# Keys from stacked partitions, padding rows written early, and a pair's values moved half by GpSimd and half by DMA

## What was changed

- Keys of the slots: the 3 x 96 rows of the three products are laid into 128 + 128 + 32 rows. `a_hi`, `a_lo`, `ctxt_hi` and a new `ctxt_again` have all 128 partitions, their upper 32 filled by DMAs (`ctx_spread`, seven DMAs for each context block; ten once for the weights). A group is two matmuls of 128 rows per half (`keys_most`), and the last 32 rows of four groups come from `keys_left`, at four row positions, into four banks. VectorE splits the context before the end of the softmax.
- Values: `z_in` has two buffers. Of a pair's four quarters, two go over by DMA, and the two that keep their partitions are copied by GpSimd (`z_stay`, two copies of 64 x 1024), in its order behind the scatter of pair p-1.
- Padding: all rows of the table (a region of 2048 for each expert, and the spare tiles) are written near the start by nine DMAs, 9.1 MB, from the padding tile; the count after pair 12 and the eight DMAs behind it are gone.

```diff
-    REGION = T + P
+    REGION = T
     SPARE = TILES - NT
-    PADDED = NT - 3
-    PADS = NT - PADDED + 1
+    PADS = 5
+    CHUNKS = (E * NT + SPARE) // PADS
+    assert CHUNKS * PADS == E * NT + SPARE and CHUNKS % 3 == 0
...
-        z_in = z_all[:, 3, :, :, :]
+        x_in = sb("x_in", [P, NB, 4, D])
+        z_in = (z_all[:, 3, :, :, :], x_in[:, :, :, :].rearrange("p (a e) b d -> p a (e b) d", a=2))
...
-            for n in range(SPARE):
-                sp.dma_start(routed[E * REGION + P * n:E * REGION + P * (n + 1), :], pad_row[:, 0, :]
-                             ).then_inc(spare_ok, 16)
+            padded = routed.rearrange("(p c k) r -> p c (k r)", c=CHUNKS, k=PADS)
+            for n in range(0, CHUNKS, 3):
+                sp.dma_start(padded[:, n:n + 3, :],
+                             pad_row[:, :, :].rearrange("p k r -> p (k r)").unsqueeze(1).broadcast_to([P, 3, PADS * ROW])
+                             ).then_inc(pad_ok, 16)
 
...
-                    for h2 in range(2):
-                        sp.dma_start(z_all[L * h2:L * (h2 + 1), p % 3, b, :, :], z_in[L * b:L * (b + 1), h2, :, :]
-                                     ).then_inc(z_in_ok[p % 3], 16)
+                    h2 = 1 - b
+                    sp.dma_start(z_all[L * h2:L * (h2 + 1), p % 3, b, :, :], z_in[p % 2][L * b:L * (b + 1), h2, :, :]
+                                 ).then_inc(z_in_ok[p % 3], 16)
+
+            def ctx_spread(n):
+
+                q = n % 2
+                sp.wait_ge(ctxt_lo_ok, n + 1)
+                for to, of_ in ((ctxt_hi[C:P, q, :], ctxt_lo[0:THIRD, q, :]),
+                                (ctxt_again[0:C, q, :], ctxt_hi[0:C, q, :]),
+                                (ctxt_again[C:P, q, :], ctxt_lo[THIRD:2 * THIRD, q, :])):
+                    sp.dma_start(to.bitcast(F32), of_.bitcast(F32)).then_inc(ctx_more_ok[q], 16)
+                for r in range(4):
+                    sp.dma_start(ctxt_left[THIRD * r:THIRD * (r + 1), q, :].bitcast(F32),
+                                 ctxt_lo[2 * THIRD:C, q, :].bitcast(F32)).then_inc(ctx_more_ok[q], 16)
 
             ctx_load(2)
             ctx_load(3)
+            ctx_spread(1)
+            sp.wait_ge(a_hi_ok, 4)
+            sp.dma_start(a_hi[C:P, :, :, :].bitcast(F32), a_hi[0:THIRD, :, :, :].bitcast(F32)).then_inc(a_more_ok, 16)
+            sp.dma_start(a_lo[C:P, :, :, :].bitcast(F32), a_hi[THIRD:2 * THIRD, :, :, :].bitcast(F32)
+                         ).then_inc(a_more_ok, 16)
+            for r in range(4):
+                for c in range(2):
+                    sp.dma_start(a_left[THIRD * r:THIRD * (r + 1), :, c, :].bitcast(F32),
+                                 a_hi[2 * THIRD:C, c, r:HP:4, :].bitcast(F32)).then_inc(a_more_ok, 16)
             z_apart(1)
             for p in range(NT - 2):
+                if p % 2 == 0 and p // 2 + 2 < CB:
+                    ctx_spread(p // 2 + 2)
                 z_apart(p + 2)
                 if p % 2 == 0 and p // 2 + 4 < CB:
                     ctx_load(p // 2 + 4)
 
 
 
-            sp.wait_ge(pad_at_ok, 1)
-            for e in range(E):
-                at = sp.value_load(pad_at[0:1, e:e + 1], min_val=e * REGION, max_val=e * REGION + T + P - PADS * P)
-                sp.dma_start(routed[bass.ds(at, PADS * P), :].rearrange("(c p) r -> p c r", p=P), pad_row[:, :, :]
-                             ).then_inc(pad_ok, 16)
...
+            def z_stay(p):
+
+                pl.wait_ge(kz_ok, number[VALUES, p, 3] + 1)
+                wait(pl, o2_ps, p - 2)
+                if p == 1:
+                    pl.wait_ge(x1b_ok, NB)
+                else:
+                    pl.wait_ge(rs2_ok, p - 1)
+                if p >= 3:
+                    pl.wait_ge(scat_ok[p % 3], 16 * (p // 3))
+                for b in range(2):
+                    rows = slice(L * b, L * (b + 1))
+                    g.tensor_copy(z_all[rows, p % 3, b, :, :], z_in[p % 2][rows, b, :, :]).then_inc(z_stay_ok, 1)
+                    pl.wait_ge(z_stay_ok, 2 * p - 1 + b)
+
...
             def scatter(p):
 
-                if p == PADDED:
-                    pl.wait_ge(pad_ok, 16 * E)
+                if p == 0:
+                    pl.wait_ge(pad_ok, 16 * CHUNKS // 3)
...
+            z_stay(1)
             for p in range(NT - 1):
                 rstd(p)
                 if p >= 1:
                     scatter(p - 1)
+                if p + 2 < NT:
+                    z_stay(p + 2)
...
+            def keys_most(k):
+
+                o, q, g = bank_of(number[k]), k[1] % 2, k[2]
+                pe.wait_ge(ctx_more_ok[q], ctx_more(k[1]))
+                pe.wait_ge(kz_ok, was_of(number[k]) + 1)
+                for c in range(2):
+                    half = o[:, 256 * c:256 * (c + 1)]
+                    mm(half, a_hi[:, c, g, :], ctxt_hi[:, q, :], start=(c == 0), stop=False)
+                    mm(half, a_lo[:, c, g, :], ctxt_again[:, q, :], start=False, stop=False)
+
+            def keys_left(four):
+
+                q = four[0][1] % 2
+                for c in range(2):
+                    for r, k in enumerate(four):
+                        rows = slice(THIRD * r, THIRD * (r + 1))
+                        m = mm(bank_of(number[k])[:, 256 * c:256 * (c + 1)], a_left[rows, k[2] // 4, c, :],
+                               ctxt_left[rows, q, :], start=False, stop=(c == 1))
+                        if c == 1:
+                            m.then_inc(kz_ps, 1)
 
...
                     pe.wait_ge(z_in_ok[p % 3], z_total(p))
+                    pe.wait_ge(z_stay_ok, 2 * p)
...
                 prob_transposes(p)
-                for g in keys_of(p):
-                    group(number[g])
+                keys = keys_of(p)
+                for k in keys[:3]:
+                    keys_most(k)
                 if p >= 1:
                     ranks(p - 1)
+                if keys:
+                    keys_most(keys[3])
+                    keys_left(keys)
                 attend(p)
-                if p == PADDED:
-                    expert_counts(PADDED)
...
-                    if g == 0 and at >= 2:
-                        act.wait_ge(z_in_ok[(at - 1) % 3], z_total(at - 1))
-                    m = a(z_in[:, :, 2 * g:2 * g + 2, :], o.rearrange("p (a c d) -> p a c d", a=2, c=2), ACT.Copy)
+                    if at == 1:
+                        act.wait_ge(r1_ok, NB)
+                    elif g == 0 and at >= 3:
+                        act.wait_ge(z_in_ok[(at - 2) % 3], z_total(at - 2))
+                        act.wait_ge(z_stay_ok, 2 * (at - 2))
+                    m = a(z_in[at % 2][:, :, 2 * g:2 * g + 2, :], o.rearrange("p (a c d) -> p a c d", a=2, c=2), ACT.Copy)
...
-                if p == PADDED:
-                    read_ranks(p - 1)
-                softmax_end(p + 1)
                 if p % 2 == 0 and p // 2 + 2 < CB:
                     split_ctx(p // 2 + 2)
-                if p >= 1 and p != PADDED:
+                softmax_end(p + 1)
+                if p >= 1:
                     read_ranks(p - 1)
                 add_x1(p)
                 stats2(p)
-                if p == PADDED:
-                    dve.wait_ge(count_ps, 1)
-                    v.tensor_tensor(pad_at[:, :], rank_bank[0:1, :], region_base[0:1, :], ALU.add
-                                    ).then_inc(pad_at_ok, 1)
...
```

More of the change, by code:

```diff
@@ L86, in build_program @@
         x_hi, x_lo = (split[:, 2, :], split[:, 3, :]), (split[:, 4, :], split[:, 5, :])
-        b_lo = split[:, :, :].rearrange("p n k -> p (n k)")[0:C, 0:2 * HP * D].rearrange("p (a c d) -> p a c d", a=2, c=HP)
-        a_hi = sb("a_hi", [C, 2, HP, D], F32R)
-        a_lo = sb("a_lo", [C, 2, HP, D], F32R)
+        b_lo = split[:, :, :].rearrange("p n k -> p (n k)")[:, 0:2 * HP * D].rearrange("p (a c d) -> p a c d", a=2, c=HP)
+        a_hi = sb("a_hi", [P, 2, HP, D], F32R)
+        a_lo = sb("a_lo", [P, 2, HP, D], F32R)
+        a_left = split[:, 4, :].rearrange("p (a c d) -> p a c d", a=2, c=2)
         b_hi = sb("b_hi", [C, 2, HP, D], F32R)
@@ L111, in build_program @@
         ss_sb = kf[:, 7168:8192].rearrange("p (a t) -> p a t", a=2)
-        x_in = sb("x_in", [P, NB, 4, D])
         ssv = sb("ssv", [P, 4])
@@ L124, in build_program @@
         ctxt = keyt_in[0:C, :].rearrange("c (q t) -> c q t", q=2)
-        ctxt_hi = sb("ctxt_hi", [C, 2, 256], F32R)
+        ctxt_hi = sb("ctxt_hi", [P, 2, 256], F32R)
+        ctxt_again = sb("ctxt_again", [P, 2, 256], F32R)
+        ctxt_left = sb("ctxt_left", [P, 2, 256], F32R)
         ctxt_lo = sb("ctxt_lo", [C, 2, 256], F32R)
@@ L160, in build_program @@
         tl_skip = sb("tl_skip", [1, E])
-        past = sb("past", [1, TILES, E])
         past_n = sb("past_n", [1, TILES])
-        skip = sb("skip", [1, TILES, E])
         skip_n = sb("skip_n", [1, TILES])
@@ L166, in build_program @@
         row_of = sb("row_of", [1, TILES], I32)
-        pad_at = sb("pad_at", [1, E], I32)
         taken = [0]
@@ L196, in build_program @@
         ot = part(U, D)
```

(51 more changed lines are left out.)

## The computation

```python
# x (32, 64, 128), ctx (32, 64, 96); layernorm without weights after each block
def attn(x, K, V):                      # K, V: 512 x 128
    g = gelu(einsum('bld,sd->bls', x, K), approximate=False)
    return (g / norm(g, axis=-1) * sqrt(512)) @ V
def xattn(x, ctx, Wq, Wk, Wv, Wo, bo):  # 16 heads of 64, softmax over the 64 keys of the sequence
    q, k, v = heads(x @ Wq), heads(ctx @ Wk), heads(ctx @ Wv)
    return softmax(q @ k.T / 8) @ v @ Wo + bo
def ffn(x, W1, b1, W2, b2, Wr, br):     # 8 experts, hidden 512, the best one per token
    logits = x @ Wr + br
    e = argmax(logits); gate = softmax(logits)[e]
    return gate * (gelu(x @ W1[e] + b1[e], approximate=False) @ W2[e] + b2[e])
x = layernorm(x + attn(x, ...))
x = layernorm(x + xattn(x, ctx, ...))
x = layernorm(x + ffn(x, ...))
```

## Baseline

| | before |
|---|---|
| time, median of 3 (lowest to highest) | 300.71 us (299.99 to 301.44) |
| profiled execution | 300.56 us, span 298.5 us |
| PE, DVE, ACT, POOL busy | 91%, 69%, 55%, 29% |
| PE in the 40 slices of the span (tenths) | 8999999999999999999999999998790589999950 |
| PEclk in the same slices | 9999999999999999999999999999688599999995 |
| DMA moved | 32.53 MB, mean 109 GB/s |

### One profiled run, no edit

How to read it: one execution, slowest core, us unless ns; L and a number is a source line. 1 busy time by engine, 2 the same in 40 slices (tenths; PEclk the granted TensorE clock), 3 DMA queues, 4 the chain that set the end, 5 groups by cost and what they waited for, 6 DMA issues and landing times.

```text
span 298.5 us, 6685 instructions
## 1 busy us (share of the span) xinstructions
PE 270.7 (91%) x2144; PEld 222.2 (74%) x2146; DVE 207.1 (69%) x717; ACT 165.6 (55%) x397; POOL 85.2 (29%) x132
## 2 busy tenths in 40 slices
PE   8999999999999999999999999998790589999950
PEld 4699987697788788779778778875670259999950
DVE  2458996877678678677876877866732627889870
ACT  2885557885476467458538646733510336777730
POOL 4013734001202201210220220221111302889884
PEclk9999999999999999999999999999688599999995
DMA  3999400060652662463364265255385021222110
GB/s 99 362 404 409 88 2 2 0 143 0 156 125 53 148 141 57 119 143 80 94 144 102 57 152 127 54 124 114 88 234 147 27 45 32 74 56 68 48 34 7
DMA packets 17825, 32.53 MB, mean 109 GB/s; under 512 B 2669, under 2 KB 11759, under 8 KB 17536
## 3 DMA queue, kind: packets, MB, share of 16 engines
q1 hardware_dynamic: 16400, 29.72, 37.9%
q0 software_dynamic: 1248, 2.14, 2.3%
q10 hardware_dynamic: 144, 0.26, 0.4%
HBM read 11.61 MB, written 5.22 MB: 56 GB/s over the span
## 4 chain that ended last, share of the span: by engine, by line
PE 60%; POOL 11%; DMA 9%; issue 7%; SPq 5%; DVE 3%; ACT 3%; POOLq 1%; DVEq 0%; ACTq 0%
PE b L695 8%; PE b L665 8%; POOL out L511 6%; PE b L637 5%; PE b L572 5%; PE b L629 5%; PE b L630 5%; PE b L631 5%; POOL kp_all L520 4%; PE b L639 4%; PE b L638 4%; PE b L676 4%; DMA z_all<-z_all 4%; SPq L387 2%; SPq L402 2%
## 5 line engine op out<-in xcount | busy, mean ns | idle before, releaser
L875 ACT ACTIVATE z_all<-b 128x512 f32<-128x512 f32 x60 | 34.8, 597 | 61.4 <-DMA z_all<-z_all 36.2
L477 POOL TENSOR_TENSOR ve<-mv,eps 128x1 f32<-128x1 f32 x16 | 2.9, 183 | 139.7 <-DVE mv L1131 139.6
L629 PE MATMUL b<-ctxt_hi,a_hi 96*128 96x256 f32 x128 | 37.4, 292 | 0.2 <-DVE split L1068 0.2
L630 PE MATMUL b<-ctxt_lo,a_hi 96*128 96x256 f32 x128 | 36.1, 282 | 0.0
L631 PE MATMUL b<-ctxt_hi,a_lo 96*128 96x256 f32 x128 | 36.1, 282 | 0.0
L868 ACT ACTIVATE kp_all<-b 128x512 f32<-128x512 f32 x64 | 33.8, 624 | 0.6
L947 ACT ACTIVATE kp_all<-b,kp_all 128x128 f32<-128x128 f32 x92 | 26.3, 371 | 13.1 <-PE b L780 13.1
L695 PE MATMUL b<-z_all,pt_sb 128*64 128x128 f32 x512 | 33.1, 285 | 0.3 <-issue 0.2
L665 PE MATMUL b<-kp_all,x1t_all 128*64 128x512 f32 x128 | 30.3, 595 | 0.0
L695 PEld LDWEIGHTS b<-z_all,pt_sb 128*64 128x64 f32 x512 | 29.3, 142 | 1.3 <-issue 0.7
L637 PE MATMUL b<-b_hi,ctxt_hi 96*128 96x512 f32 x64 | 28.1, 440 | 0.0
(11 more groups left out here) (140 smaller groups left out, 584.2 us busy)
## 6 DMA issues: line engine op xcount, KB each, us to landing
z_all<-z_all SPq DMA_DIRECT2D x60, 256.0 KB, 4.5
ew_all<-in_experts SPq DMA_DIRECT2D x1, 2576.0 KB, 15.2
routed_rows<-pad_row SPq DMA_DIRECT2D x8, 264.0 KB, 3.6
w_all<-in_w SPq DMA_DIRECT2D x1, 2048.0 KB, 19.6
kp_all<-routed_rows SPq DMA_DIRECT2D x23, 66.0 KB, 1.9
x_in<-in_x SPq DMA_DIRECT2D x2, 512.0 KB, 6.2
x1t_all<-in_xt SPq DMA_DIRECT2D x3, 256.0 KB, 4.1
keyt_in<-in_ctxt SPq DMA_DIRECT2D x8, 96.0 KB, 5.3
```

What stands on the lines that cost most here:

```text
L629: mm(half, ah, ctxt_hi[:, q, :], start=True, stop=False)
L630: mm(half, ah, ctxt_lo[:, q, :], start=False, stop=False)
L875: m = a(z_in[:, :, 2 * g:2 * g + 2, :], o.rearrange("p (a c d) -> p a c d", a=2, c=2), ACT.Copy)
```

## Timing with the edit

Change in run time: -3.7%.

The changed kernel took 290.25 us (median of 4, 287.87 to 292.65) beside 300.35 us for the kernel before: the ratio is 0.9632, 95% interval 0.9561 to 0.9703. The ratio leaves out the fourth execution, 292.65 us, which ran in the slower state. The profiled execution took 289.62 us, its span is 287.9 us, 10.6 us under the 298.5 us of before.

A forecast was written before the change was run, and what follows sets the result against it. TensorE was taken to bound full slots, and waits for values and padding the stretch behind them. 300.7 - 14 (behind the slots) - 4.5 (in the slots) = 282.2, called 282 us; range 273 to 292 us.

The forecast's parts named there:

- The slots are bound by TensorE: In a full slot: TensorE has no gap, busy for all of a 10 us window at full clock.
- 4.5 us for 13 slots: Keys in the slots: half of the 9 us that fewer matmul times would save over 13 slots.
- its 9 us: Keys in the slots: six matmul times of 0.12 us go, 0.7 us a slot, 9 us over 13 slots.
- the loop over VectorE, ScalarE and GpSimd: In the slots: it releases the next slot's transposes and may run close behind TensorE, so only 4.5 us were counted.
- The padding runs early, ahead of the slots: Near the start: the 9.1 MB of padding run early, ahead of the slots; no time was counted for them.
- Behind the slots 14 us go: Behind the last slots: the 5.25 us values wait and the padding wait up to 229.66 go, 14 us less.
- GpSimd's copies fit, as said: In the slots: two copies take at most 5.3 us a slot, where GpSimd has 8.2 of ten free.
- The strongest case for slower: Copies disturb VectorE, holding rstd up 1.2 us in each of 14 slots: 303 us; slower had chance 0.04.

## Review

### Why the time fell by ten us and not by eighteen

**The main cause.** The gain is the early padding and the second staging buffer, both behind the slots. The kernel before with only these two took 291.12 us, a ratio of 0.9636 (0.9597 to 0.9676) to its own before; the whole change has 0.9632 (0.9561 to 0.9703). Early padding alone gave 0.9805, the second buffer alone 0.9892. Stacked keys with GpSimd's copies and the spread DMAs (those that fill the upper partitions for the stacked keys) add nothing that can be measured: the spans are 287.9 us with them and 288.2 without. By the two intervals an effect of up to about 2.4 us either way could hide there (an estimate: 0.0071 and 0.0040 of 300 us, added as squares).

**Where the forecast and the spans part.** A saving of 18.5 us was forecast, 14 behind the slots and 4.5 in them; the span fell by 10.6. Below, rstd is GpSimd's reciprocal deviation behind each pair's attend; "the slots" are the 12 from rstd of pair 0 to rstd of pair 12, and "behind the slots" is from there to rstd of pair 15. Behind the slots 8.1 us went instead of 14, in the slots 5.6 us instead of 4.5, the start cost 2.65 us that the forecast had at nothing, and the end 0.4.

**"The slots are bound by TensorE" was right.** A window inside the slots shows TensorE busy 10.00 us of ten at clock 1.00 in both kernels, and the slot shrank from 10.67 us (both buffers, keys as before) to 10.25 us by what the keys lost. The prediction counted 4.5 us for 13 slots; over 12 slots the two traces differ by 5.0 us (128.02 us with the keys as before, 123.03 us with stacked ones). That 4.5 and 5.0 lie close is in part luck. The prediction had halved its 9 us in case the loop over VectorE, ScalarE and GpSimd ran close behind TensorE, and that loop never showed: TensorE was busy for 120.0 of the 120 us from 75 to 195. What reduced the saving from 0.72 to 0.42 us a slot was the price of the matmuls. The prediction had the eight shallow ones, four at a time, cost as much as two deep ones, 0.24 us; they took 0.44 us. And the deep one behind the two small rank matmuls, which now stand between the keys, took 0.22 instead of 0.12 us. The shallow ones do run together, for eight one after another would take 0.96 us at the 0.12 us of a deep one (an estimate). The Trainium skill ("TensorE: Matmul & The Clock Gate", "Why this matters for your kernels") says that matmuls of 32 rows at four row positions run concurrently and measured 3.07 times for four of 512 columns; here, at 256 columns, it is 0.96 / 0.44 = 2.2 times, so the concurrency agrees and the factor is smaller.

**"The padding runs early, ahead of the slots" missed the queue.** The bytes did land in time, but the nine padding DMAs and the spreads are issued by one queue. SP stood in the padding issues until 42.9 us (one of them 15.8 us long), and 19 further issues of 0.6 to 2.4 us brought the last spread for the weights to 61.3 us. TensorE waited 2.2 us for it and then ran slot 0's keys at 0.21 instead of 0.12 us a matmul, for the granted clock was 0.50 (the 1.2 GHz level) from 64.6 to 67.6 us; in the kernel before it was 1.00 all through 60 to 70 us. The first rstd came at 71.44 us, against 68.53 with the keys as before and no spreads: 2.9 of the 5.0 us that the stacked keys save were given back before slot 1. That the padding ahead of them is the cause was shown by issuing four of the nine padding DMAs behind those spreads: the last of these spreads was then issued by 51.1 us and the first rstd came at 67.93 us. The kernel still got slower, ratio 0.9807, a span 5.5 us longer than the changed kernel's. For one thing the spreads for slot 1 now waited behind the four, and TensorE waited 4.6 us for them, which makes 2.8 us net of the earlier start. The other 2.7 us were lost behind the slots at a low clock (below).

**"Behind the slots 14 us go" is the step that failed.** Both waits were there and went, but the size was not right. The prediction took rstd of the last pair from 231.3 to 217 us: it gave softmax, values and attend of the last pairs 11 us from 205.88 us on, an estimate that no row carried. Counted from the same point, 8.5 us behind rstd of pair 12, they took 15.8 us in the kernel with only the two buffers and the early padding, and 17.3 us in the changed kernel. Nor was the whole stretch in which padding DMAs were on their way open: in the kernel before, attend of pair 15 ran from 221.59 to 223.56 us and its moments were ready at 224.60, and this was in the timeline of that kernel:

```profile
221.59 1.97 PE L695 MATMUL b<-z_all,pt_sb 128*64 128x128 f32 x32 [0.24 <-issue]
...
224.42 0.18 DVE L1131 BATCH_NORM_AGGREGATE mv<-st 128x2 f32<-128x6 f32 x1
...
229.94 1.03 POOL L487 DMA_INDIRECT routed_rows<-row,posi  x1 [9.41 <-DMA routed_rows<-pad_row]
230.99 0.20 POOL L477 TENSOR_TENSOR ve<-mv,eps 128x1 f32<-128x1 f32 x1
```

The padding wait that could be won was 230.99 - 224.60 = 6.4 us, and early padding alone won 5.6 us of time. Before 224.60 there is a chain over ScalarE's exponentials, VectorE's softmax and moments, GpSimd and TensorE that the change leaves as it is. The second buffer shortened mainly one link of it, from rstd of pair 13 to rstd of pair 14, from 11.70 to 8.82 us with the padding early in both. Pairs 12 to 15 took 33.88 us before, 24.33 with both these changes, and 25.80 in the changed kernel, 8.1 us less than before. The 217 us were named before any slot gain was taken off, and the kernel reached 220.27 with all of its slot gain in it.

**TensorE's clock has a part in that stretch,** which the prediction had in no term. Attend of pair 14, with early padding alone and then with the second buffer too, and the windows from 212 to 217 us of the same two kernels (the number before the last two is the granted clock):

```profile
215.23 3.27 PE L692 MATMUL b<-z_all,pt_sb 128*64 128x128 f32 x32
212.40 1.97 PE L692 MATMUL b<-z_all,pt_sb 128*64 128x128 f32 x32 [0.32 <-ACT pt_sb L887]
```

```profile
212.00:217.00 5.00, 4.19 (x29) 4.08 (x31) 3.29 (x10) 3.88 (x10) 0.00 (x0) 0.50 0.46 91
212.00:217.00 5.00, 4.68 (x50) 3.36 (x48) 4.11 (x14) 1.91 (x6) 0.93 (x3) 1.00 0.85 191
```

With one buffer ScalarE waits until 211.35 us for the DMAs that empty it, TensorE has nothing from 210.9 to 212.7 us, and what follows runs at 0.50. So 1.3 of the 2.9 us by which this link got shorter are attend, at full clock instead of mostly half. How the rest divides between the shorter wait and the clock was not tested. The clock was 1.00 from 200 to 220 us in the kernel with only the two buffers' change, and 0.50 from 212 to 216 us in the kernel before. In the changed kernel it fell too, to 0.50 from 208.0 to 211.2 us, behind a wait of 2.07 us; with the keys as before it stayed at 1.00 behind a wait of 2.06 us. So the wait alone does not say when it falls, and why these two differ is open.

**GpSimd's copies fit, as said, and were worth something that the prediction did not name.** They, 64 rows of 1024 elements each, take 1.17 and 1.55 us each on average, under the 2.6 us that the add's rate gave, and no slot grew by them. Their use is to take two DMA issues a slot off SP, 1.10 us of issuing instead of 3.12: with all four quarters by DMA and stacked keys the 12 slots took 127.59 instead of 123.03 us, the spreads came late five times by up to 1.1 us, and the ratio rose to 0.977. Without stacked keys they buy nothing: with the keys as before, the kernel with the copies has a ratio of 0.9651 and the one with four DMAs 0.9636. They cost about 1 us behind the slots, where VectorE is on the path: pairs 12 to 15 took 25.24 us with them and 24.33 without, keys as before and the clock at 1.00 in both. The disturbance is of small VectorE instructions on SBUF: `seen_b` 0.92 instead of 0.15 us, `oh_b` 1.01 instead of 0.23. The Trainium skill ("SBUF — State Buffer", "SBUF: two separate sides") says that a GpSimd instruction and a VectorE instruction that runs in a two-port mode, or has two SBUF inputs while the GpSimd one reads SBUF, hold one shared port pair by turns, each for a whole instruction. For VectorE instructions with two SBUF inputs the trace agrees, as this stretch of a slot shows (timeline of the kernel after):

```profile
158.71 3.15 POOL L522 COPY z_all<-z_all 64x1024 f32<-64x1024 f32 x2 [3.36 <-ACT z_all L947]
...
159.73 1.23 DVE L1193 TENSOR_TENSOR pn_sb<-pe_sb,pinv 128x1024 f32<-128x1024 f32 x1
...
160.95 0.92 DVE L1230 TENSOR_TENSOR seen_b<-seen_b,oh_b 128x8 bf16<-128x8 bf16 x1
```

`pn_sb`, with two SBUF inputs, runs at its usual 1.23 us and the two copies around it take 3.15 us instead of the 2.13 that a pair took behind slot 13, where no such instruction fell between; then `seen_b` ends at 161.87, with the second copy at 161.86. In which mode `oh_b`, with one tensor as input, ran is not shown. In a slot VectorE has slack for that, behind the slots it has not.

**The strongest case for slower did not come.** It had GpSimd's copies hold rstd up by 1.2 us in each slot. The distance of two rstd was 10.2 to 10.3 us all through the slots.

**The account,** changed kernel against the one with only early padding and two buffers, from the two traces: the first rstd 3.0 us later (71.44, 68.41), the slots 5.0 us shorter (123.03, 128.03), pairs 12 to 15 1.5 us longer (25.80, 24.33), the rest 0.2 us longer; in all 0.3 us, spans of 287.9 and 288.2 us.

What stays open: what sets the clock behind the slots in each of these kernels, and whether the padding could be issued from another queue, so that both the early start and the shorter slots are kept. That was not tried.

### What to carry to other kernels

Before counting a wait as won, find what is ready when it ends and when that was ready: the exposed part is the difference to the next-latest input, here 6.4 us of a stretch of 13. A DMA is also an instruction of the queue that issues it; a change that adds seven spreads for each context block and nine long transfers to one queue has to be costed by that queue's list of issues in order, not by the bytes. Where a change has parts, run the pair of parts alone before crediting the cleverest one: here two plain ones carried all of the gain.

### What the runs showed of the hardware

- A DMA issue on SP is not a fixed price. In the changed kernel spreads of 32 KB took 1.2 to 1.6 us from 46.6 to 53.6 us, with the DMA engines busy all of the time, and 0.60 us for most of them from there to 61.3 us, with the engines busy 0.60 of the time. One padding issue stood for 15.80 us while earlier padding was still being written.
- Eight matmuls of 32 rows by 256 columns at four row positions took 0.44 us together, where deep ones of 256 columns took 0.12 us each.
- A 64x1024 copy on GpSimd took 1.17 us on average into `z_all` from one tile and 1.55 us from another part of `z_all` itself; the source alone does not set this, for a pair of copies took 3.15 us from either of them (at 158.71 and 189.47 us) where `pn_sb` of VectorE lay between, and 2.13 us where nothing did.
- VectorE instructions of 128x8 elements, 0.15 to 0.23 us otherwise, took up to 1.01 us beside such a copy.
- Two waits of TensorE for spreads, 2.2 and 4.6 us long, were each followed by keys at 0.21 us a matmul instead of 0.12, at a granted clock of 0.50 for these 3 us. A wait of 2.07 us behind the slots was followed by 0.50 in the changed kernel, one of 2.06 us by 1.00 in the same kernel with the keys as before.
